# Self-attention with the experts' front: another order of the work on all four engines, and one maximum in place of two steps in the token factor

## What was changed

The order of the calls in the four bodies is changed, some steps are moved to an earlier or later turn, the token factor takes one maximum with a constant where it took a step on GpSimd to form the floor and a maximum with it, and the ring of PSUM banks that the experts use is listed in another order. The semaphore `m_fl` and the tile that it guarded go.

```diff
@@ -758,7 +758,7 @@
         ROOT_D = float(D) ** 0.5
         KH = HID // P
         m_st, m_mv = sb("m_st_sb", [P, 6]), sb("m_mv_sb", [P, 2])
-        m_fl, m_cl, m_rn = sb("m_fl_sb", [P, 1]), sb("m_cl", [P, 1]), sb("m_rn_sb", [P, 1])
+        m_cl, m_rn = sb("m_cl", [P, 1]), sb("m_rn_sb", [P, 1])
         se_ss, se_cl, se_rn = sb("se_ss_sb", [P, NK]), sb("se_cl", [P, NK]), sb("se_rn_sb", [P, NK])
         seT = sb("seT", [P, SLOTS])
         xr = sb("xr", [P, D])
@@ -906,34 +906,34 @@
                 return
 
             def body(g, par, near):
+                if near(-4):
+                    logits(g - 4)
+                if near(-3):
+                    logits_T(g - 3)
+                if near(-2):
+                    turn_tokens(g - 2)
+                if near(-1):
+                    turn_probs(g - 1)
+                if near(0):
+                    scores(g)
+                if near(1, 2):
+                    turn_x(g + 1)
+                if near(-1):
+                    values(g - 1, 1 - par)
                 if near(1, 1):
                     project(g + 1)
+                if near(-4):
+                    turn_comb(g - 4)
+                if near(1, 1):
+                    project_v(g + 1)
                 if near(-1):
                     project_out(g - 1)
-                if near(-3):
-                    turn_comb(g - 3)
                 if near(-4):
                     turn_disp(g - 4)
-                if near(-2):
-                    logits(g - 2)
-                if near(-2):
-                    logits_T(g - 2)
-                if near(1, 1):
-                    project_v(g + 1)
-                if near(0):
-                    turn_probs(g)
-                if near(-1):
-                    turn_tokens(g - 1)
-                if near(1):
-                    scores(g + 1)
-                if near(2, 2):
-                    turn_x(g + 2)
-                if near(0):
-                    values(g, par)
 
             pe.wait_ge(s["om_sb"], G)
             pe.wait_ge(s["wo_masks"], 1)
-            for g in range(-2, G + 4):
+            for g in range(-1, G + 4):
                 body(g, g % 2, lambda k, start=0: start <= g + k < G)
 
         def self_act(act, turn=None):
@@ -999,28 +999,28 @@
                 return
 
             def body(g, par, near):
-                if near(1, 2):
-                    norm_T(g + 1)
-                if near(-3):
-                    comb_exp(g - 3)
-                if near(-1):
-                    values_copy(g - 1)
                 if near(0):
                     exps(g)
                 if near(-3):
                     disp_exp(g - 3)
-                if near(-3):
-                    comb_copy(g - 3)
+                if near(-4):
+                    comb_copy(g - 4)
                 if near(-4):
                     disp_copy(g - 4)
-                if near(0, 1):
-                    value_blocks(g, par)
+                if near(-1):
+                    tokens_copy(g - 1)
                 if near(0):
                     probs_copy(g)
-                if near(-1):
-                    tokens_copy(g - 1)
-
-            pipeline(act, body, 1, 4)
+                if near(-3):
+                    comb_exp(g - 3)
+                if near(2, 2):
+                    norm_T(g + 2)
+                if near(1, 1):
+                    value_blocks(g + 1, 1 - par)
+                if near(0):
+                    values_copy(g)
+
+            pipeline(act, body, 2, 4)
 
         def self_rotary(dve, g):
             dve.wait_ge(s["s_qk_mm"], g + 1)
@@ -1114,34 +1114,34 @@
                 dve.reciprocal(d_rec[:], d_sum[:]).then_inc(s["m_drec"], 1)
 
             def body(g, par, near):
+                if near(-4):
+                    disp_differences(g - 4)
                 if near(-1):
                     differences(g - 1)
-                if near(-4):
-                    disp_differences(g - 4)
                 if near(0, 1):
                     self_rotary(dve, g)
+                if near(1, 2):
+                    ln_apply(dve, 1, g + 1)
                 if near(-1):
                     sums(g - 1)
                 if near(-2):
                     update(g - 2)
-                if near(1, 2):
-                    ln_apply(dve, 1, g + 1)
+                if near(-1):
+                    reciprocals(g - 1)
                 if near(-2):
                     token_stats(g - 2)
-                if near(-1):
-                    reciprocals(g - 1)
+                if near(2, 2):
+                    ln_stats(dve, 1, g + 2)
                 if near(-1):
                     normalise(g - 1)
-                if near(-4):
-                    disp_sum(g - 4)
                 if near(-2):
                     tokens(g - 2)
                 if near(-4):
+                    disp_sum(g - 4)
+                if near(-4):
                     disp_rec(g - 4)
-                if near(2, 2):
-                    ln_stats(dve, 1, g + 2)
-                if near(-3):
-                    comb_max(g - 3)
+                if near(-4):
+                    comb_max(g - 4)
                 if near(-3):
                     disp_max(g - 3)
                 if near(0):
@@ -1186,9 +1186,7 @@
             def token_scale(g):
 
                 wait_apart(pool, (s["m_mv"], g + 1))
-                pool.tensor_scalar(m_fl[:], m_mv[:, 1:2], LN_EPS, 1e-24 / D, ALU.add, ALU.mult).then_inc(s["m_fl"], 1)
-                wait_apart(pool, (s["m_fl"], g + 1))
-                pool.tensor_scalar(m_cl[:], m_mv[:, 1:2], m_fl[:, 0:1], None, ALU.max).then_inc(s["m_clip"], 1)
+                pool.tensor_scalar(m_cl[:], m_mv[:, 1:2], LN_EPS * 1e-24 / D, None, ALU.max).then_inc(s["m_clip"], 1)
                 pool.wait_ge(s["m_clip"], g + 1)
                 pool.tensor_tensor(m_rn[:], m_cl[:], pow_half[:], ALU.pow).then_inc(s["m_rn"], 1)
 
@@ -1198,26 +1196,26 @@
                 pool.tensor_tensor(d_p, d_e, d_rec[:].unsqueeze(2).broadcast_to([P, NK * BG, S]), ALU.mult).then_inc(s["m_d"], 1)
 
             def body(g, par, near):
+                if near(0, 1):
+                    self_rotate(pool, g)
+                if near(0, 1):
+                    key_blocks(pool, g)
                 if near(-2):
                     token_scale(g - 2)
                 if near(0, 1):
-                    key_blocks(pool, g)
-                if near(2, 2):
-                    ln_pow(pool, 1, g + 2)
+                    query_blocks(pool, g)
                 if near(-4):
                     disp_out(g - 4)
                 if near(-1):
                     add_bias(pool, 1, g - 1, r_s["bo"])
-                if near(1, 1):
-                    self_rotate(pool, g + 1)
-                if near(1, 1):
-                    query_blocks(pool, g + 1)
+                if near(2, 2):
+                    ln_pow(pool, 1, g + 2)
 
             pipeline(pool, body, 2, 4)
 
 
         MISC = bank[5]
-        RING = bank[0:4] + [bank[6], KVB]
+        RING = [bank[0], bank[1], bank[3], bank[6], KVB, bank[2]]
 
 
         def moe_slot(g, k, b):
```

More of the change, by code:

```diff
@@ L114, in perceiver @@
             s_qk_mm s_kr s_qk w_sum w_dif w_self s_v_mm  s_qbd s_kbd s_sc_mm s_max s_sub s_exp s_sum s_rec s_p s_vm
-            s_pt_mm s_pt_sb s_pv_mm s_ot s_out_mm se_ss se_rn se_sb se_mm seT_sb m_st m_mv m_fl m_rn m_xr m_xrT_mm
+            s_pt_mm s_pt_sb s_pv_mm s_ot s_out_mm se_ss se_rn se_sb se_mm seT_sb m_st m_mv m_rn m_xr m_xrT_mm
             m_xrT m_lg_mm m_lgT_mm m_xw_mm m_cmax m_c m_crec m_cT_mm m_cT m_dmax m_dsub m_dexp m_dsum m_drec
```

## What the kernel has to compute

```python
def _layernorm(x, axis=-1, eps=1e-05):
    return (x - mean) / sqrt(var + eps)

def _L0_attn_ref(x, Wqkv, bqkv, Wout, bout):      # 16 heads, 8 wide
    q, k, v = split(x @ Wqkv + bqkv)
    q = q * cos + rotate_half(q) * sin
    k = k * cos + rotate_half(k) * sin
    probs = softmax(einsum('bhtd,bhsd->bhts', q, k) / sqrt(D), axis=-1)
    return merge_heads(einsum('bhts,bhsd->bhtd', probs, v)) @ Wout + bout

def _L0_ffn_ref(x, gamma_x, gamma_slot, slot_embeds, w1, w2):
    def rms_norm(t, gamma):
        n = maximum(norm(t, axis=-1, keepdims=True), 1e-12)
        return t / n * sqrt(t.shape[-1]) * gamma
    xn, se = rms_norm(x, gamma_x), rms_norm(slot_embeds, gamma_slot)
    logits = einsum('bsd,etd->bset', xn, se)
    dispatch = softmax(logits, axis=1)                 # over the tokens
    slots = einsum('bsd,bset->betd', xn, dispatch)
    processed = gelu(slots @ w1) @ w2
    combine = softmax(logits.reshape(b, s, e * t), axis=-1)
    return einsum('bnd,bsn->bsd', processed, combine)
```

## Baseline

| what | value |
| --- | --- |
| time, median of 3 runs | 992.65 us (992.43 to 993.52) |
| profiled execution: own time, span of its trace | 992.82 us, 991.0 us |
| busy over the span: PE, DVE, ACT, POOL | 868.1, 665.6, 696.1, 381.2 us |
| the 16 `maxes` of the stage (L1054), first and last start | 264.4 and 403.6 us |
| granted TensorE clock, 265 to 285 us, and 305 to 405 us | 0.68 of full speed, 1.00 |

### One profiled run, no edit

One profiled execution on the slowest core, in us unless ns is written; L12 is line 12 of the kernel. 1 busy time (PEld: TensorE's weight loads), 2 busy tenths in 40 slices (PEclk: granted clock), 3 DMA queues, 4 the chain that ended last, 5 costly groups with the idle time before them and its releaser, 6 DMA issues. The chain is left out here.

```text
span 991.0 us, 27388 instructions
## 1 busy us (share of the span) xinstructions
PE 868.1 (88%) x8142; PEld 577.8 (58%) x8142; DVE 665.6 (67%) x1827; ACT 696.1 (70%) x2009; POOL 381.2 (38%) x740
## 2 busy tenths in 40 slices
PE   6999999999678888789999998999999999793343
PEld 4777777776566777623333334777777777451121
DVE  3787787788468898742122223777877887687886
ACT  4888888887235666677777776888888888333554
POOL 3554564463647767400000002444644654431110
PEclk9999999999689999999999999999999999655555
DMA  6111111111000000000000000111111110000000
GB/s 223 39 37 32 38 36 37 37 33 33 1 1 2 1 1 2 1 1 2 1 1 2 1 1 18 39 32 42 32 37 37 32 37 17 2 1 0 0 21 22
DMA packets 23529, 23.06 MB, mean 23 GB/s; under 512 B 2224, under 2 KB 22832, under 8 KB 23344
## 3 DMA queue, kind: packets, MB, share of 16 engines
q1 hardware_dynamic: 23472, 22.32, 7.4%
HBM read 21.26 MB, written 1.05 MB: 23 GB/s over the span
## 5 line engine op out<-in xcount | busy, mean ns | idle before, releaser
L450 ACT ACTIVATE probs<-scores_ps,neg_max 128x257 f32<-128x257 f32 x512 | 236.4, 475 | 28.5 <-DVE neg_max L529 28.3
L529 DVE TENSOR_REDUCE neg_max<-scores_ps 128x1 f32<-128x257 f32 x512 | 184.4, 417 | 43.4 <-PE scores_ps L286 43.3
L294 PE MATMUL bank<-cols_first,probs 128*128 128x128 f32 x1024 | 148.1, 277 | 0.4 <-DVE x_all L563 0.4
L294 PEld LDWEIGHTS bank<-cols_first,probs 128*128 128x128 f32 x1024 | 116.0, 141 | 18.4 <-issue 16.4
L224 POOL TENSOR_SCALAR veps<-mv 128x1 f32<-128x1 f32 x80 | 17.9, 224 | 256.8 <-DVE mv L218 256.7
L1364 ACT ACTIVATE probs<-scores_ps 128x512 f32<-128x512 f32 x172 | 91.2, 602 | 30.6 <-PE scores_ps L1293 15.5
L286 PE MATMUL scores_ps<-kT,q_bd 32*128 32x257 f32 x1024 | 109.6, 428 | 2.7 <-ACT probs L450 0.8
L450 ACT ACTIVATION_READ_ACCUMULATOR probs<-scores_ps,neg_max 128x1 f32 x512 | 103.9, 203 | 0.0
L676 POOL TENSOR_TENSOR oH<-oT 128x256 f32<-128x256 f32 x32 | 23.3, 729 | 191.5 <-DVE oT L556 191.5
L548 DVE COPY v_key<-bank 128x256 f32<-128x256 f32 x128 | 54.3, 424 | 44.6 <-PE bank L273 27.4
L649 POOL TENSOR_TENSOR ctxT<-ctxT,cols_first 128x256 f32<-128x256 f32 x128 | 77.2, 614 | 9.7 <-DMA ctxT<-in_ctx_main 9.7
(11 more groups left out here) (211 smaller groups left out, 1955.1 us busy)
## 6 DMA issues: line engine op xcount, KB each, us to landing
ctxT<-in_ctx_main SPq DMA_DIRECT2D x128, 128.0 KB, 2.0
cols_last<-in_cols_last SPq DMA_DIRECT2D x1, 1057.5 KB, 10.5
x_all<-in_x SPq DMA_DIRECT2D x1, 960.0 KB, 7.3
cols_moe<-in_cols_moe SPq DMA_DIRECT2D x1, 769.0 KB, 7.3
cols_self<-in_cols_self SPq DMA_DIRECT2D x1, 644.0 KB, 8.3
out_x<-x_all SPq DMA_DIRECT2D x1, 512.0 KB, 3.2
row_rest<-in_row_rest SPq DMA_DIRECT2D x1, 449.0 KB, 8.4
out_x<-x_all SPq DMA_DIRECT2D x1, 384.0 KB, 3.3
```

The costliest lines, as they stand in the source:

```text
L294: mm = pe.transpose(PTB[k][:, (c % 2 * KB + kb) * P:(c % 2 * KB + kb + 1) * P], probs[:, b, c, kb * P:(kb + 1) * P], ident[:])
L450: nc.scalar.activation(probs[:, b, c, :], bank[c][:, 0:KM + 1], ACT.Exp, bias=neg_max[:, b, c:c + 1], scale=1.0, accum_out=row_sum[:, b, c ...
L529: dve.tensor_reduce(neg_max[:, b, c:c + 1], bank[c][:, 0:KM + 1], AX.X, ALU.max, negate=True).then_inc(s["mx_sb"], 1)
```

## Timing with the edit

New time over old: 1.0071, so slower.

| what | before | after |
| --- | --- | --- |
| time, median of 6 runs each | 992.92 us (991.53 to 995.85) | 999.71 us (998.35 to 1003.3) |
| ratio after to before, 95% interval | | 1.0071 (1.0053 to 1.0089) |
| profiled execution: own time, span | 992.82, 991.0 us | 1003.3, 1001.5 us |

The kernel became slower by 0.7%. The execution that was profiled after is the slowest of its six, so the two traces are compared stage by stage and not by their ends. The ratios of the experiments further down are taken against executions of the kernel before that were made beside them (median 995.36 us for the first three, 993.50 us for the last two), and not against 992.92 us.

What follows compares the result with a forecast made beforehand. Neither TensorE nor VectorE was saturated; a three-engine loop of 9.17 us per turn set the self-attention stage. Saving 0.45 us in about 12 turns (5.4), less 1.5 in the last turns, gave 3.9 and 988.7 us, between 982.0 and 994.0.

Steps and rivals of the forecast that it cites:

- The loop: Self-attention stage: a loop through three engines, from one `self_rotary` to the next, sets the turn of 9.17 us.
- The first half of the turn: From `self_rotary` through GpSimd's steps to the end of `tokens`: 5.45 us, to become about 4.65 with one step gone.
- The second half: TensorE's token transpose, scores, values and projection, beside VectorE's maxima and differences: 3.72 us, to grow to 4.0 to 4.1.
- the block operation beside it: GpSimd's block step running beside `tokens`; `tokens` should still end only behind such a step; no separate size.
- The saving of 0.45 us in about 12 turns: Full turns of the self-attention stage: each falls from 9.17 to some 8.7 us, so 5.4 us go.
- the turn of the probabilities: TensorE step, 0.60 us, some 0.5 overlapped before; now stands between token transpose and scores, lengthening the second half.
- The start: Self-attention stage from the first to the sixth `maxes`; the prediction named no size for it.
- The end: Last turns: give back about 1.5 us, as the last group's `comb_max` waits behind its dispatch sum and reciprocal.
- The strongest way to slower: TensorE's scores queue behind the token transpose, so `tokens` holds the loop; turn 0.4 us longer, about 999 us.
- the sum: Whole kernel: 5.4 us saved in full turns, about 1.5 given back in the last turns, 3.9 us net.

Runs made afterwards that it cites:

- the first three: Changed kernel with combine side one turn earlier, 996.97 us; kernel before with the one maximum alone, 987.29 us; changed kernel with the two factor steps put back, 1015.5 us.
- the last two: Changed kernel with probabilities turned ahead of the tokens on TensorE, 996.03 us; changed kernel with that and the combine side one turn earlier, 994.02 us.

## Review

### Why the prediction was wrong

The main cause: the new order costs more than the shorter token factor gives. In the traces the self-attention stage took 174.75 us before and 179.16 after. With the one maximum alone, in the old order, it took 167.51 us, and the whole kernel 987.29 us, ratio to before 0.9902 (0.9873 to 0.9931). With the new order alone, the two old steps put back, the kernel took 1015.5 us, ratio 1.0193 (1.0153 to 1.0234). So on top of the short factor the order costs 11.7 us of the stage (179.16 less 167.51), and the factor, alone, saves 7.2. These stage times come from one trace each; the ratios, from several executions, point the same way. Two parts of that cost were shown by undoing them in the changed kernel: putting the combine side back by one turn took 4.5 us off the stage (ratio 1.0011 where the change has 1.0071), and turning the probabilities ahead of the tokens on TensorE, as before, took off 4.9 (ratio 1.0022). Both together took off 7.5 (ratio 1.0000). The cause of the other 4.2 us stays open.

Point by point:

- The loop was read rightly. The prediction said that a turn is set from one `self_rotary` to the next through GpSimd's token factor to the end of `tokens`, and on through TensorE's scores, values and projection. Taking a step out of the factor, with the old order kept, shortened the turn from about 9.1 to about 8.7 us.
- The first half of the turn was forecast at 4.65 us and measured 4.94 (355.48 to 360.42). The forecast subtracted the removed step, 0.80 us, from a chain that no longer stood in the same order. After the change the factor starts 2.88 us behind `self_rotary`, where it started 2.61 behind it: it waits 0.23 us for the token statistics, since the residual update waits 0.22 us for the output projection, which TensorE now does later. The second half, forecast at 4.0 to 4.1, measured 3.96 (360.42 to 364.38).
- That `tokens` ends only behind the block operation beside it held: 360.42 against 360.33.
- The saving of 0.45 us in about 12 turns, 5.4 us, was the first mis-sized term, and the largest. From the sixth to the sixteenth `maxes`, ten intervals, the time went from 90.6 to 89.4 us, 1.3 saved: some 0.2 us in each of the first seven, and nothing in the last three (26.77 us before, 27.02 after). The prediction saw that the turn of the probabilities would join the loop and charged it as a smaller gain; moved out of the loop again, the ten intervals took 87.1 us.
- The start had no term at all. It lost 1.9 us (48.6 to 50.5): TensorE idled 2.22 us ahead of the token transpose at 304.91 us and then ran the scores in 1.91 us at half clock, against 1.05 at full. Over the five intervals the granted clock was 0.83 before and 0.79 after. With the combine side a turn earlier the start took 48.4 us, with the probabilities turned first 47.2, both at 0.87. That the idle time kept the clock down is argued, not shown.
- The end was put at 1.5 us and lost 3.8 (25.0 to 28.8 from the last `maxes` to the first expert matmul). The prediction counted the last group's maximum behind its dispatch sum. What came was a further turn: the last logits started 4.73 us behind those of the group before them, since both go through one PSUM bank. The dispatch transposes stood behind this chain on TensorE and started 1.97 us after their input was ready, against 0.05 before, and the first matmul with the experts' weights then ran at half clock, 2.05 us against 1.02. With the combine side a turn earlier that wait was 0.06 us and the end took 26.4 us. Of the kernels traced only the one before had no half clock in its last turns.
- The strongest way to slower named the right place, the scores held behind `tokens`, but as a turn 0.4 us longer, and gave about 999 us. The turn became shorter; the loss was in the first and last turns. That 999 lies near the measured 999.71 is luck.

The step that failed is the sum: a gain per turn times the full turns, with the gain too large, nothing for the start and too little for the end. It gave the stage 3.9 us less, and the traces have 4.4 more. Of the 8.3 us between them 4.1 lie in the full turns, 1.9 in the start and 2.3 in the end.

The stage explains 4.4 of the 6.8 us between the medians (5.3 to 8.8 by the interval). In the two traces, 10.5 us apart, the other 6.1 us lie outside the stage, beside a lower granted clock of TensorE: 2.95 us ahead of it, where TensorE also started 1.69 us later and the clock from 20 to 40 us was 0.83 against 0.91, and 3.1 us behind it, where the changed kernel's trace has a stretch of 20 us at 0.83 and the one of before has none. The trace of the one maximum in the old order, too, has a stretch at half clock behind the stage (0.86 over 20 us), and that of the new order alone has none, so such a stretch does not come from the new order alone. How much of the 6.8 us is due to them is open: 33 further executions of the kernel before took 991.2 to 993.8 us where the mean granted clock was 0.916 or more and 996.8 to 999.9 us where it was 0.911 or less, and the six of the changed kernel had 0.906 to 0.912, in part by the half clock that it adds in its own first and last turns.

### What to carry to other kernels

Price a new order of a software pipeline in three places: the full turn, the filling and the emptying. With only 16 groups, moving one branch a turn later cost 4.5 us of a stage of 175, 2.4 of them at the end, where a bare chain stands alone and holds up the work behind it on the same engine, and none in the full turns. When a change joins a shorter step with a new order, time each alone: here the step alone gave 1% and the order took more than that back. When two traces are compared, hold the unchanged parts and their granted clock side by side, too: here these parts alone lay 6 us apart. Of two steps that wait for different producers, put the one that is ready first in front, so that the late one does not hold the other back on an in-order engine.

### What the hardware showed beyond that

TensorE's half clock came back inside the full turns in one kernel, that with the new order and the two steps of the factor put back. There TensorE waited about 2 us for the tokens in each turn and idled no longer than that in one piece; the granted clock was 0.91 from 340 to 360 us, and single turns took 10.2 to 11.0 us instead of 9.7 to 9.8. In the changed kernel, where it waited 1.1 us, the granted clock of the full turns was 1.00. The rows show two durations for the same work, 1.02 and 2.05 us for the expert weights, 1.05 and 1.91 for the scores. The Trainium skill, "TensorE: Matmul & The Clock Gate", section "Part 1: The HAM clock gate", states that this gate gives the clock two states, 1.2 and 2.4 GHz, and none between. These rows agree: 2.05 is twice 1.02, and the scores at 1.91 lie close to twice 1.05.

VectorE's `tokens` took 1.05 to 1.08 us beside a GpSimd block operation in each order tried, and 0.33 to 0.35 us in the last two turns, where none ran. In the full turns it lost each time: it is released by a GpSimd instruction, and GpSimd's next one starts at once. The Trainium skill, "SBUF — State Buffer", section "Who interferes with whom", says that a VectorE instruction in a mode that uses two ports, which a `tensor_scalar` like this one can enter, contends with GpSimd, and that whichever of the two issues first holds the shared port pair for its whole instruction. The trace agrees with 1.08 against 0.35 us. GpSimd's `m_cl`, with the one maximum in the old order, took 0.55 us beside VectorE's `normalise`, ending just behind it, and 0.22 us in the changed kernel's full turns, where `normalise` comes later. No order in this study took `tokens` out of its collision in the full turns, so what that would bring is open.
